# New orders on TensorE and ScalarE, the block table from running mask sums, and products of zeros in TensorE's waits

## The edit

TensorE takes the transposition of X and the logits of an older tile ahead of the first value sum of a newer one, and the rank matmuls between the two value sums. The steps `best` and `rank` move from slot 20 to 17, `place` and `index` from 22 to 20, and the table from slot 27 to 23. The rank takes the fixed base as a matmul of its own, so that the running sum on POOL holds the masks alone, and the table is formed from that sum in 2 matmuls where it took 32. POOL takes 3 of the 16 parts of the value product instead of 4. For tiles above 3, TensorE multiplies a tile of zeros by itself 6 times after the q and k projection and 6 times before the v projection, into a bank that nobody reads; 16 such products stand ahead of the first projection of the kernel.

```diff
@@ stage_project, DVE and TensorE
+                nc.vector.memset(still[:], 0.0).then_inc(still_set, 1)
...
+                pe.wait_ge(still_set, 1)
+                for i in range(16):
+                    pe.matmul(ps[7][:, 0:P], still[:], still[:], start=True, stop=True)
                 for ch in range(NCH):
                     pe.wait_ge(x_split, ch + 1)
@@ PLAN
-    "best": 20, "rank": 20, "place": 22, "index": 22, "scatter0": 23, "gate": 23, "scatter1": 27,
+    "best": 17, "rank": 17, "place": 20, "index": 20, "scatter0": 23, "gate": 23, "scatter1": 27,
-TABLE_AT = LAST
+TABLE_AT = 23
@@ Heads
-    VALUE_POOL = 4
+    VALUE_POOL = 3
-    PE_ORDER = ("project_qk", "table", "values0", "turn_x", "logits", "values1", "rank", "output", "project_v")
+    PE_ORDER = ("project_qk", "turn_x", "logits", "values0", "rank", "values1", "table", "output", "project_v")
     def _project_qk(self, pe, t):
         pe.wait_ge(self.x_split, t // 2 + 1)
         self._project(pe, t, "qk", slice(0, 512), 512).then_inc(self.qk_ready, 1)
+        self._keep_awake(pe, t)
+
+    def _keep_awake(self, pe, t):
+        if t > ALONE:
+            for i in range(6):
+                pe.matmul(self.still_bank[:, 0:P], self.still[:], self.still[:], start=True, stop=True)
     def _project_v(self, pe, t):
+        self._keep_awake(pe, t)
         self._project(pe, t, "v", slice(512, 768), 256).then_inc(self.v_ready, 1)
@@ _rank
+        pe.matmul(rank, self.ones[:], self.base[:], start=True, stop=False)
         if t:
-            pe.wait_ge(self.counted_on, t)
-        pe.matmul(rank, self.ones[:], self.before[:, t % 2, :] if t else self.base[:], start=True, stop=False)
+            if t > 1:
+                pe.wait_ge(self.counted_on, t)
+            pe.matmul(rank, self.ones[:], self.before[:, t % 2, :] if t > 1 else self.mask[:, 0, :], start=False, stop=False)
@@ _table
-        for u in range(self.T):
-            pe.matmul(bank[0:EXPERTS, 0:1], self.mask[:, u, :], self.ones[:, 0:1], start=u == 0, stop=u == t)
-        for u in range(self.T):
-            mm = pe.matmul(bank[:, 448:448 + EXPERTS], self.ones[:], self.mask[:, u, :], start=u == 0, stop=u == t)
-        mm.then_inc(self.counted, 1)
+        pe.wait_ge(self.counted_on, self.T)
+        total = self.before[:, self.T % 2, :]
+        pe.matmul(bank[0:EXPERTS, 0:1], total, self.ones[:, 0:1], start=True, stop=True)
+        pe.matmul(bank[:, 448:448 + EXPERTS], self.ones[:], total, start=True, stop=True).then_inc(self.counted, 1)
@@ pool
-            if "rank" in steps and t + 1 < self.T:
+            if "place" in steps and t >= 1:
                 pool.wait_ge(self.masked, t + 1)
-                if t >= 1:
+                if t >= 2:
                     pool.wait_ge(self.counted_on, t)
                     pool.wait_ge(self.rank_ready, t)
-                nc.gpsimd.tensor_tensor(self.before[:, (t + 1) % 2, :], self.before[:, t % 2, :] if t else self.base[:], self.mask[:, t, :],
-                                        ALU.add).then_inc(self.counted_on, 1)
+                nc.gpsimd.tensor_tensor(self.before[:, (t + 1) % 2, :], self.before[:, t % 2, :] if t > 1 else self.mask[:, 0, :], self.mask[:, t, :],
+                                        ALU.add).then_inc(self.counted_on, 2 if t == 1 else 1)
```

More of the change, by code:

```diff
@@ L149, in dve, with stage_project @@
         nc.vector.tensor_tensor(self.wl[:, i], self.wf[:, i], self.wh[:, i].bitcast(F32), ALU.subtract).then_inc(self.lo_ready, 1)
-def stage_project(k, d, prepare, XH, XL, X, ident, half, half_set, qh, ql, kh, kl, V):
+def stage_project(k, d, prepare, still, still_set, XH, XL, X, ident, half, half_set, qh, ql, kh, kl, V):
     nc = k.nc
@@ L687, with __init__ @@
     SCORE_POOL = 8
-    VALUE_POOL = 4
+    VALUE_POOL = 3
     SCATTER_FIRST = 4
-    def __init__(self, k, c, X, XH, XL, ident, half, cos, sin, wh, wl, wo, router, banks, more_banks, x_split, consts, xs, cleared_rows):
+    def __init__(self, k, c, X, XH, XL, ident, half, still, still_bank, cos, sin, wh, wl, wo, router, banks, more_banks, x_split, consts, xs, cleared_rows):
         nc = k.nc
@@ L695, in __init__ @@
         self.banks, self.more_banks, self.x_split, self.xs, self.cleared_rows = banks, more_banks, x_split, xs, cleared_rows
+        self.still, self.still_bank = still, still_bank
         self.T, self.ST = X.shape[1], cos.shape[1]
@@ L1429, in scale, with stage_attention_to_experts @@
         self.norm.scale(dve, u, y, y).then_inc(self.finished, 1)
-def stage_attention_to_experts(k, d, split, first_ffn, zero, attention, XH, XL, X, ident, half, cos, sin, wh, wl, wo, router, wg, wu, wd, s_gu, s_down, out):
+def stage_attention_to_experts(k, d, split, first_ffn, zero, still, attention, XH, XL, X, ident, half, cos, sin, wh, wl, wo, router, wg, wu, wd, s_gu, s_down, out):
     nc = k.nc
@@ L1457, in stage_attention_to_experts @@
                               (ps[0], ps[1], ps[2:4], ps[4]))
-        heads = Heads(k, c, X, XH, XL, ident, half, cos, sin, wh, wl, wo, router, ps[5:8], ps[0:3], ffn.xl_out, consts, xs, cleared_rows)
+        heads = Heads(k, c, X, XH, XL, ident, half, still, ps[4], cos, sin, wh, wl, wo, router, ps[5:8], ps[0:3], ffn.xl_out, consts, xs, cleared_rows)
         first_ffn.close()
@@ L1598, in build @@
         half = k.sb("half", [P, 1], F32)
+        still = k.sb("still", [P, P], F32)
+        still_set = k.sem("still_set")
         zero = k.sb("zero", [P, FILL], F32)
@@ L1613, in build @@
             prepare = Prepare(k, c, d, (cos, sin, wh, wl, wo, router, wg, wu, wd, s_gu, s_down))
-            stage_project(k, d, prepare, XH, XL, X, ident, half, half_set, qh, ql, kh, kl, V)
+            stage_project(k, d, prepare, still, still_set, XH, XL, X, ident, half, half_set, qh, ql, kh, kl, V)
             attention = Attention(k, c, prepare, XH, XL, X, ident, half, qh, ql, kh, kl, V)
-        stage_attention_to_experts(k, d, split, first_ffn, zero, attention, XH, XL, X, ident, half, cos, sin, wh, wl, wo, router, wg, wu, wd, s_gu, s_down, out)
+        stage_attention_to_experts(k, d, split, first_ffn, zero, still, attention, XH, XL, X, ident, half, cos, sin, wh, wl, wo, router, wg, wu, wd, s_gu, s_down, out)
 def layouts(i):
```

## What the kernel has to compute

```python
x = _layernorm(x + _L0_attn_ref(x, ...))     # ordinary attention over 1024 tokens
x = _layernorm(x + _L0_ffn_ref(x, ...))
x = _layernorm(x + _L1_attn_ref(x, ...))     # heads against heads, inside each token:
#   q, k = apply_rope(x @ wq.T), apply_rope(x @ wk.T); v = x @ wv.T       (b, s, 16, 16)
#   scores = einsum('bshd,bstd->bsht', q, k) / sqrt(16)
#   out    = einsum('bsht,bstd->bshd', softmax(scores), v) @ wo.T
x = _layernorm(x + _L1_ffn_ref(x, ...))      # top 8 of 64 experts, plus one shared expert
#   topv, topi = top_k(x @ gate_w.T, 8); rw = softmax(topv)
```

## Where the time went without the edit

| what | value |
|---|---|
| time, median of 3 runs | 1013.82 us (1012.41 to 1016.35) |
| the profiled execution, its span | 1014.86 us, 1013.0 us |
| busy: PE, DVE, ACT, POOL | 808.5, 583.7, 359.7, 497.1 us |
| 0 to 20 us: PE busy, granted clock | 11.27 us, 1.00 |
| 350 to 375 us (head attention alone): PE, DVE, ACT, POOL busy, granted clock | 18.28, 18.54, 4.72, 18.16 us of 25, 0.80 |
| 700 to 725 us (experts): PE busy, DMA share | 25.00 us of 25, 1.05 |

### One profiled run, no edit

The page is one execution under the profiler, slowest core; times in us unless marked ns, Lnnn a source line. Parts: engine busy times, 40 slices in busy tenths (PEclk is TensorE's granted clock), DMA queues, the critical chain, the costliest instruction groups (busy, mean ns, idle before and its releaser), DMA issues.

```text
span 1013.0 us, 15667 instructions
## 1 busy us (share of the span) xinstructions
PE 808.5 (80%) x5064; PEld 681.2 (67%) x5064; DVE 583.7 (58%) x1362; ACT 359.7 (36%) x816; POOL 497.1 (49%) x530
## 2 busy tenths in 40 slices
PE   5999999998988666676777666689988888886394
PEld 4888887765765565666666555588877777775373
DVE  5545554276465777776677776236565655433184
ACT  4333332433222211111121121415655655655251
POOL 0000102352122576676677776533777777777331
PEclk9999999999999778788787877769999999999698
DMA  6099920000000531111111111144999999991594
GB/s 205 2 332 325 352 72 0 12 1 1 1 0 1 169 136 47 42 53 53 42 43 42 53 53 43 67 143 145 383 372 355 319 321 301 313 315 46 202 372 173
DMA packets 90851, 149.56 MB, mean 148 GB/s; under 512 B 15544, under 2 KB 70795, under 8 KB 88722
## 3 DMA queue, kind: packets, MB, share of 16 engines
q1 hardware_dynamic: 75410, 114.89, 34.3%
q0 software_dynamic: 15360, 33.67, 9.0%
HBM read 87.37 MB, written 69.50 MB: 155 GB/s over the span
## 4 chain that ended last, share of the span: by engine, by line
PE 32%; POOL 17%; issue 17%; DVE 16%; DMA 10%; ACT 3%; POOLq 0%; ACTq 0%; SPq 0%; DVEq 0%
DMA results<-sb_y_block,sb_result_places 8%; DVE bank L1060 6%; POOL rows L1005 5%; POOL results L1383 5%; PE attention_o L389 4%; PE attention_s L362 4%; PE bank L520 4%; PE bank L1407 3%; POOL sb_prod L975 3%; PE bank L538 3%; POOL sb_pv L994 3%; PE bank L843 2%; PE bank L1296 2%; PE bank L1311 2%; PE bank L1281 1%
## 5 line engine op out<-in xcount | busy, mean ns | idle before, releaser
L1383 POOL DMA_INDIRECT results<-sb_y_block,sb_result_places x192 | 189.3, 986 | 86.1 <-issue 46.6
L843 PE MATMUL bank<-sb_ident,sb_pv 128*128 128x128 f32 x1024 | 146.5, 311 | 31.0 <-DVE sb_pv L1098 25.9
L843 PEld LDWEIGHTS bank<-sb_ident,sb_pv 128*128 128x128 f32 x1024 | 142.6, 226 | 40.7 <-DVE sb_pv L1098 39.2
L1005 POOL DMA_INDIRECT rows<-sb_rows_to_send,sb_row_index x128 | 125.5, 981 | 36.8 <-issue 35.7
L975 POOL TENSOR_TENSOR sb_prod<-sb_rope 128x1024 f32<-128x1024 f32 x32 | 74.8, 2357 | 92.9 <-ACT sb_rope L923 92.9
L1351 DVE TENSOR_TENSOR sb_inter_ffn<-sb_inter_ffn,bank 64x256 f32<-64x256 f32 x208 | 88.1, 424 | 38.0 <-ACT sb_inter_ffn L1329 32.2
L1296 PE MATMUL bank<-sb_gated_ffn,sb_w_block 128*128 128x128 f32 x768 | 104.1, 280 | 0.0
L1296 PEld LDWEIGHTS bank<-sb_gated_ffn,sb_w_block 128*128 128x128 f32 x768 | 95.9, 196 | 0.1
L1311 PE MATMUL bank<-sb_w_block,sb_inter_ffn 64*128 64x128 f32 x768 | 69.8, 301 | 27.5 <-DVE sb_inter_ffn L1351 26.4
L1338 ACT COPY sb_y_block<-bank 128x256 f32<-128x256 f32 x192 | 62.1, 375 | 70.1 <-DMA results<-sb_y_block,sb_result_places 37.2
L1311 PEld LDWEIGHTS bank<-sb_w_block,sb_inter_ffn 64*128 64x128 f32 x768 | 51.3, 189 | 41.7 <-DVE sb_inter_ffn L1351 32.5
(11 more groups left out here) (222 smaller groups left out, 1632.2 us busy)
## 6 DMA issues: line engine op xcount, KB each, us to landing
rows<-sb_zero SPq DMA_DIRECT2D x4, 6168.0 KB, 46.0
sb_w_block<-in_experts SPq DMA_DIRECT2D x128, 192.0 KB
sb_x_block<-rows SPq DMA_DIRECT2D x128, 128.5 KB
sb_w_block<-in_experts SPq DMA_DIRECT2D x32, 384.0 KB
sb_x_block<-rows SPq DMA_DIRECT2D x32, 257.0 KB
sb_prod<-results SPq DMA_DIRECT2D x8, 1024.0 KB, 5.7
sb_pv<-results SPq DMA_DIRECT2D x8, 1024.0 KB, 7.8
results<-sb_y_block,sb_result_places POOLq DMA_INDIRECT x192
```

What stands on the lines that cost most here:

```text
L843: mm = pe.matmul(self.bank("aT", t)[:, P * kc:P * kc + P], self.pv[:, g, 8 * kc:8 * kc + 8, :].rearrange("p h n -> p (h n)"), self.ident[: ...
L1005: pool.indirect_dma_start(self.xs[:], bass.IndirectOffsetOnAxis(self.idx[:, t, kk:kk + 1], 0), self.stage[:, t % 2, kk, :], None).then_inc ...
L1383: pool.indirect_dma_start(self.z[:], bass.IndirectOffsetOnAxis(self.to[:, r, blk:blk + 1], 0), self.yev[:, r, blk, :], None, bounds_check= ...
```

## Forecast, written ahead of the run

No engine is full in the head attention; once VectorE's wait goes, TensorE's loop binds at about 19.7 us a tile. Gains of 37 us there and 8 us after the last tile sum to 45 us: 969 us, range 947 to 990.

## Timing with the edit

The edit saved 3.8% of the run time.

The changed kernel takes 975.19 us (median of 4 runs, 973.39 to 977.17) against 1013.48 us: ratio 0.9618, 95% interval 0.9591 to 0.9646. It is faster by 38.3 us. The profiled executions span 973.0 and 1013.0 us, so the two traces account for 40.0 us.

The account below looks back on a forecast made before the run.

Parts of the forecast that it names:

- VectorE's wait goes, and TensorE's loop then binds at 19.7 us a tile, above POOL's 18: Head attention: transposition first removes VectorE's 5.2 us wait per tile; TensorE's loop then takes about 19.7 us, from 22.7.
- The term of 37 us: Head attention: 3 us saved per tile for some 12.5 tiles, 37 us in all.
- The zeros bring the first value sum from 5.64 us towards 3.79 us: Head attention on TensorE: zero products should shorten the first value sum; six ahead of the v projection cost 1.4 us.
- After the last tile, 8 us from the table and the earlier rank: Behind the last tile: 64 mask-count records, 2.03 + 6.10 us, nearly vanish and the last scatters start sooner; 8 us gained.
- The zeros ahead of the first projection give perhaps 1 us, tiles 0 to 2 may lose as much: Kernel start: zeros run in a wait, gaining perhaps 1 us; tiles 0 to 2, beside the feed-forward, may lose as much.
- The experts just start sooner: Experts after the head attention: bound by DMA, they only start sooner.
- 45 us were forecast: Whole kernel: the sum of the predicted gains, 45 us, giving 969 us.

## Review

### Why the prediction was right, and where it missed

The main cause of the 38.3 us is the order on TensorE in the head attention. Before, TensorE transposed an older tile's new X only behind a newer tile's first value sum (16 products with the identity, 5.64 us long in one tile). ScalarE, whose list is in order, held its copy of the rotated q and k behind the copies of that transposition and of the logits, and VectorE stood 5.3 us in every tile. With the transposition first that wait is gone from VectorE's list, and a tile takes 19.47 us instead of 22.59, 40.6 us over 13 tiles. Two kernels, both with the zeros in the head attention and with the old slots of rank, place, index and table, show it best: with TensorE's old order (the kernel before plus the zeros) the time was 997.6 us and VectorE stood 3.6 us a tile, with the new order 972.3 us and 0.65 us. The second also has POOL's smaller share, the rank's extra product and the short table; these were not tried alone, but POOL is off the chain there, and VectorE's larger part of the value product makes the chain 0.26 us longer. The 972.3 us also show that the new slots are not the cause. With only the transposition and the logits put back behind the first value sum, in the changed kernel, the time rose to 1003.3 us; part of that is a new wait, 1.2 us a tile for the mask, as the rank then stands between the two value sums. The zeros are the smaller part: without those in the head attention the changed kernel took 984.2 us.

- *VectorE's wait goes, and TensorE's loop then binds at 19.7 us a tile, above POOL's 18.* Right: 19.47 us, and the chain of waits runs through TensorE's loop from one value product to the next. POOL's work and the gaps between its sends come to 17.0 us a tile ((192.2 + 26.4) us of 250 us), below the loop. The term of 37 us measured 40.6. That the mean fell so close to 19.7 is partly luck: a tile with a fast first value sum takes 18.2 us and the next with a slow one 19.8, and the mean depends on how many tiles are fast, which the forecast did not know.
- *The zeros bring the first value sum from 5.64 us towards 3.79 us.* Half right: 6 of 14 sums ran at 3.6 us and 8 at 5.2 to 5.4 us. With no zeros in the head attention only 2 of 14 were fast, and the slow ones took up to 6.2 us. The six products ahead of the v projection, 1.34 us, stand on the chain, so about 0.6 us a tile is left. Alone in the old orders the zeros were worth more, 16 us (997.6 us): there all 12 first sums with zeros ahead were fast, which shortened the sum that the transposition waited behind, and in one tile, for example, both groups of zeros ran ahead of a wait of TensorE, of which 2.5 and 2.0 us were still left.
- *After the last tile, 8 us from the table and the earlier rank.* This step failed: 1.85 us. The forecast counted the work that vanishes (64 records of matmul, 8.1 us) and not what the new form waits for. The table now needs POOL's running sum, which stands in POOL's list behind the scatters of the tile before; TensorE waited 6.8 us for it. The last scatters do not start sooner either, as POOL has the last tile's normalization ahead of them and waits 6.8 us there, whatever the rank does. A part of the shared expert's work, which stood ahead of the table before, now comes behind it and does not fill that wait. With the table, the rank and the index left in their old slots TensorE had no such wait, and the stretch from the last value product to the first send of results was 63.8 us instead of 66.3. The new order also costs here: the last tile's first value sum starts 2.2 us later behind the value product, as the transposition and the logits stand ahead of it.
- *The zeros ahead of the first projection give perhaps 1 us, tiles 0 to 2 may lose as much.* Neither is seen: without these zeros the time was 975.1 us, with them 975.06 on the same chip, and the value product of tile 2 starts at 337.6 us in the profile before and at 337.5 and 339.5 us in two of the changed kernel. The first chunk did run at full speed (0.39 us a record from its start, where the kernel before began at 0.63), but the gain became a longer wait for the load of X, 5.4 us, behind which the next chunk ran at half speed.
- *The experts just start sooner.* Right: 246.5 us before, 246.9 after.

So 45 us were forecast and 38.3 measured by the medians, 40.0 between the two traces. In the traces the tail gave 6.2 us less than forecast, the final sum and the experts took 2.4 us more, and the head attention gave 3.6 us more: the misses partly cancel.

The Trainium skill, page "TensorE: Matmul & The Clock Gate", section "Part 1: The HAM clock gate", says that "the default state is throttled, and activity releases the throttle". The trace agrees with that much: behind waits of 1.90 and 0.46 us of TensorE the granted clock fell to 0.50 (421 to 423 us), and it was back at 1.00 from 423 us, while TensorE worked on. The value sum took 5.25 us there, and 3.63 us in the next tile, where the clock stayed at 1.00 behind the same waits; why it did stays open.

### What to carry to other kernels

When engines run fixed lists, look for the copy that one engine holds behind another tile's work: 5.3 us of wait in each tile came from two small steps that stood behind a long one in TensorE's list. Work that keeps the clock up is paid where it stands on the chain and not where it fills a wait: the same zeros were worth 16 us in the old order and 9 in the new one, so price them in the order that they will run in. Before counting removed matmuls as time, ask what the shorter form now waits for, and where that stands in its engine's list.

### What the runs showed of the hardware that was not expected

The same wait did not always cost the clock: behind the same zeros and the same 1.90 us of waiting for X, TensorE ran the first value sum at full clock in one tile (granted 1.00) and at half in another (0.82, then 0.75). The drop showed when TensorE was working again, not during the wait, where 1.00 was still granted. Of the 12 tiles whose first value sum can have zeros ahead of it, 11 had a slow sum with no zeros, 7 with them in the new order, and none with them in the old order, where one such wait was longer, 2.47 us. What decides between these tiles is not shown.
